# Second cross-attention: first chunk's maxima in pairs and three key units in its opening; experts in rounds of two couples, five projections ahead

## The edit

- Dense layer: the key unit of the first square layer is made behind the transpose that follows; that of the second is dropped there.
- Second cross-attention, opening: one key unit and 14 clock-keeping matmuls in the normalisation, in place of three units; two units behind the first chunk's scores, where 18 clock-keeping matmuls were (3 stay); the last unit behind the first pair's sums. These three use banks of their own. The scores of a chunk wait only for the keys that they read.
- First chunk: the maximum over the nine key tiles is taken by elementwise maxima between the masks, in place of two reductions. In every chunk the peak goes to TensorE as a broadcast operand of two transposes, in place of a split into two parts, a product with the identity and two matmuls.
- First pair: VectorE takes its remainder in the second chunk, GpSimd before; its sums are no longer cut in two around the transposed maxima.
- Experts: rounds of two couples (two projections, two downs, two transposes) in place of one, five projections ahead in place of four, the fifth in the bank that held the gating's scores.
- The loads of the first five couples start when the last key unit is made, in place of when the latents' keys are.

```diff
 KEY_UNITS = 2 * PAIRS
+UNITS_AT_NORM = 1
+AT_NORM = 14
...
 def keys1_bank(k, u):
+    if u >= KEY_UNITS - 3:
+        return (k.psE, k.psC, k.psF)[u - (KEY_UNITS - 3)][:, :]
     return k.psB[:, u % 2 * HALF:u % 2 * HALF + HALF]
...
 def ffn0_scalar(a, k):
...
             a.activation(t.hid[g], t.gate[g], ACT.Gelu).then_inc(t.gelued, 1)
-        keys1_take(a, k, 1)
         if layer == 0:
+            keys1_take(a, k, 1)
             ctx1_rows_scalar(a, k)
...
 def ffn0_tensor(pe, k):
...
             last.then_inc(t.squared, 1)
-        keys1_make(pe, k, 1)
         turn(layer + 1, 0, t.gelued)
+        if layer == 0:
+            keys1_make(pe, k, 1)
     turn(2, 1, t.gelued)
...
 def cross1_pool(pool, k):
...
     c, w = k.c1, k.c1.w
-    for e in range(PAIRS - 2):
+    pool.wait_ge(w.rested, w.before + 1)
+    for e in range(1, PAIRS - 2):
         weigh_rest(pool, w, cross1_pair(c, e), e)
...
 def cross1_vector(v, chain, k):
...
-    v.memset(c.ones.bitcast(F32), 1.0).then_inc(c.ones_ready, 1)
...
-    def masked(j):
-        if j >= 1:
-            v.wait_ge(w.rested, w.before + 2 * j - 2)
-        for g, tiles in enumerate(TILE_GROUPS):
-            n, count = j * GROUPS9 + g, len(tiles)
-            at = slice(tiles[0], tiles[0] + count)
-            v.wait_ge(c.scored, n + 1)
-            v.tensor_tensor(c.pr[j % 2][:, at, :], cross1_score(k, n)[:, 0:count, :],
-                            c.maskb[:, at, None].to_broadcast([P, count, QQ]), ALU.add).then_inc(c.masked, 1)
+    def masked_group(j, g):
+        tiles = TILE_GROUPS[g]
+        n, count = j * GROUPS9 + g, len(tiles)
+        at = slice(tiles[0], tiles[0] + count)
+        v.wait_ge(c.scored, n + 1)
+        v.tensor_tensor(c.pr[j % 2][:, at, :], cross1_score(k, n)[:, 0:count, :],
+                        c.maskb[:, at, None].to_broadcast([P, count, QQ]), ALU.add).then_inc(c.masked, 1)
+    def masked(j, groups):
+        for g in groups:
+            masked_group(j, g)
+    def tops_of_first():
+        pr, tops = c.pr[0], c.tops
+        v.wait_ge(c.masked, 2)
+        chain(v.tensor_tensor(tops, pr[:, 1:3, :], pr[:, 3:5, :], ALU.max))
+        for g in range(2, SCORE_BANKS):
+            masked_group(0, g)
+            v.wait_ge(c.masked, g + 1)
+            chain(v.tensor_tensor(tops, tops, pr[:, 1 + 2 * g:3 + 2 * g, :], ALU.max))
+        masked_group(0, SCORE_BANKS)
+        chain(v.tensor_tensor(tops[:, 0, :], tops[:, 0, :], tops[:, 1, :], ALU.max))
+        v.wait_ge(c.masked, GROUPS9)
+        v.tensor_tensor(c.top, tops[:, 0, :], pr[:, 0, :], ALU.max).then_inc(c.topped, 2)
...
         v.wait_ge(c.topT, j + 1)
-        chain(v.tensor_reduce(c.peak[:, :], topT, AX.X, ALU.max))
-        chain(v.tensor_copy(c.peak_parts[:, 0, :], c.peak[:, :]))
-        chain(v.tensor_tensor(c.peak_parts[:, 1, :], c.peak[:, :], c.peak_parts[:, 0, :].bitcast(F32), ALU.subtract))
-        need(v, c.spread, j)
-        v.tensor_tensor(c.peaks[:, :, :, :].rearrange("p a c q -> p (a c) q"), k.ident[:, None, :].to_broadcast([P, 4, P]),
-                        c.peak_parts[:, :, :].bitcast(F32).rearrange("p a c -> p (a c)")[:, :, None].to_broadcast([P, 4, P]),
-                        ALU.mult).then_inc(c.peaked, 1)
+        v.tensor_reduce(c.peak[:, :], topT, AX.X, ALU.max).then_inc(c.peaked, 1)
...
-    for j in range(CHUNKS):
-        masked(j)
+    masked(0, range(2))
+    tops_of_first()
+    peak_of(0)
+    shift(0)
+    for j in range(1, CHUNKS):
+        if j == 1:
+            masked(j, range(2))
+            weigh_rest(v, w, cross1_pair(c, 0), 0)
+            masked(j, range(2, GROUPS9))
+        else:
+            v.wait_ge(w.rested, w.before + 2 * j - 2)
+            masked(j, range(GROUPS9))
         top_of(j, 0)
...
         peak_of(j)
-        if j >= 1:
-            weigh_invert(v, k, w, 2 * j - 2)
+        weigh_invert(v, k, w, 2 * j - 2)
         shift(j)
...
 def cross1_scalar(a, k):
...
     norm_root(a, q.n)
-    keys1_take(a, k, 3)
+    keys1_take(a, k, UNITS_AT_NORM)
     query_scale(a, k, q)
...
     a.activation(c.latent_rows, k.psA[0:N, :], ACT.Copy).then_inc(c.latents_copied, 1)
+    keys1_take(a, k, 2)
...
         weigh_lead(a, w, cross1_pair(c, second), second)
+        if j == 1:
+            keys1_take(a, k, 1)
         if j >= 2:
...
 def cross1_tensor(pe, k):
...
     c, q, w = k.c1, k.q1, k.c1.w
-    keys1_make(pe, k, 3)
+    keys1_make(pe, k, UNITS_AT_NORM)
+    keep_clock(pe, k, k.psF, AT_NORM)
     norm_turn(pe, k, q.n, k.y, k.psC)
...
             need(pe, c.masked, n - SCORE_BANKS + 1)
-            if n == 0:
-                pe.wait_ge(k.p1.taken, KEY_UNITS)
+            if g == 0:
+                pe.wait_ge(k.p1.taken, 4 * (j + 1) if j < 2 else KEY_UNITS)
             for u, t in enumerate(TILE_GROUPS[g]):
...
         pe.wait_ge(c.peaked, j + 1)
-        for part in range(2):
-            last = pe.matmul(k.psD[:, QQ:2 * QQ], c.ones[:, :], c.peaks[:, part, :, :], start=(part == 0), stop=(part == 1))
+        for e in range(2):
+            last = pe.transpose(k.psD[:, QQ + e * P:QQ + (e + 1) * P], c.peak[:, e:e + 1].to_broadcast([P, P]), k.ident[:, :])
         last.then_inc(c.spread, 1)
...
     scores(0, range(SCORE_BANKS, GROUPS9))
-    keep_clock(pe, k, k.psE, 12)
+    keys1_make(pe, k, 2)
     turn_top(0)
-    keep_clock(pe, k, k.psE, 6)
-    pe.wait_ge(c.ones_ready, 1)
+    keep_clock(pe, k, k.psF, 3)
     spread(0)
...
             weigh_sums(pe, k, w, ended + 1, range(LAST_SCORES_AFTER, K9))
-        weigh_sums(pe, k, w, first, range(0, TOP_AFTER))
+        weigh_sums(pe, k, w, first, range(0, TOP_AFTER) if j > 1 else range(K9))
+        if j == 1:
+            keys1_make(pe, k, 1)
         if j < CHUNKS:
...
             weigh_turn(pe, k, w, ended, 2)
-        weigh_sums(pe, k, w, first, range(TOP_AFTER, K9))
+        if j > 1:
+            weigh_sums(pe, k, w, first, range(TOP_AFTER, K9))
         if j < CHUNKS:
...
-AHEAD = 4
+AHEAD = 5
+RING = 4
+ROUNDS = (COUPLES + 1) // 2
+def round_of(i):
+    return range(2 * i, min(2 * i + 2, COUPLES))
...
 def experts_vector(v, chain, k):
...
         v.wait_ge(t.silued, j + 1)
-        need(v, t.turned, j - 1)
-        v.scalar_tensor_tensor(out=t.hid[j % 2], in0=t.act[j % AHEAD], scalar=t.weight[:, j:j + 1], in1=t.sums[j % AHEAD][:, P:2 * P],
+        need(v, t.turned, j - RING + 1)
+        v.scalar_tensor_tensor(out=t.hid[j % RING], in0=t.act[j % AHEAD], scalar=t.weight[:, j:j + 1], in1=t.sums[j % AHEAD][:, P:2 * P],
                                op0=ALU.mult, op1=ALU.mult).then_inc(t.hidden, 1)
...
         v.wait_ge(t.turned, j + 1)
-        need(v, t.downed, j - 1)
-        v.tensor_copy(t.hT[j % 2], t.turns[j % 2][:, 0:P]).then_inc(t.copied, 1)
-    for j in range(COUPLES + 1):
-        if j < COUPLES:
+        need(v, t.downed, j - RING + 1)
+        v.tensor_copy(t.hT[j % RING], t.turns[j % 2][:, 0:P]).then_inc(t.copied, 1)
+    for j in round_of(0):
+        hide(j)
+    for i in range(ROUNDS):
+        for j in round_of(i + 1):
             hide(j)
-        if j >= 1:
-            copy(j - 1)
+        for j in round_of(i):
+            copy(j)
     fold_vector(v, chain, k, t.fold, k.psE)
...
 def experts_tensor(pe, k):
...
         need(pe, t.hidden, j - AHEAD + 1)
+        if j == AHEAD - 1:
+            pe.wait_ge(t.scored, 1)
         w = k.stream.at(f"e1_{j}")[:, 0:4 * D].rearrange("p (h k n) -> p h k n", h=2, k=KD)
...
         need(pe, t.copied, j - 1)
-        pe.transpose(t.turns[j % 2][:, 0:P], t.hid[j % 2], k.ident[:, :]).then_inc(t.turned, 1)
+        pe.transpose(t.turns[j % 2][:, 0:P], t.hid[j % RING], k.ident[:, :]).then_inc(t.turned, 1)
...
         for h in range(2):
-            last = pe.matmul(k.psE[N * h:N * h + N, 0:D], t.hT[j % 2][:, N * h:N * h + N], w[:, h, :], start=(j == 0),
+            last = pe.matmul(k.psE[N * h:N * h + N, 0:D], t.hT[j % RING][:, N * h:N * h + N], w[:, h, :], start=(j == 0),
                              stop=(j == COUPLES - 1))
...
-    for j in range(COUPLES + AHEAD):
-        if j < COUPLES:
+    for j in range(AHEAD - 2):
+        project(j)
+    for i in range(ROUNDS + 1):
+        for j in range(2 * i + AHEAD - 2, min(2 * i + AHEAD, COUPLES)):
             project(j)
-        if AHEAD - 1 <= j < COUPLES + AHEAD - 1:
-            turn(j - AHEAD + 1)
-        if j >= AHEAD:
-            down(j - AHEAD)
+        if i >= 1:
+            for j in round_of(i - 1):
+                down(j)
+        for j in round_of(i):
+            turn(j)
...
 def allocate(nc, sc, i):
...
     wkh, wkl = (sc.within(weights_region, f"wk_{u}", n * weights_size, [P, KD, INNER], F32R) for n, u in enumerate(("hi", "lo")))
-    spread = sc.within(weights_region, "c1_spread", 3 * weights_size // 2, [P, S], F32R)
     ws = sb("workspace", [P, 8 * S])
...
     c.maskb, c.peak = sb("c1_maskb", [P, K9]), sb("c1_peak", [P, 2])
-    c.peaks = spread[:, 0:HALF].rearrange("p (a c q) -> p a c q", a=2, c=2)
-    c.ones = spread[:, HALF:HALF + P]
```

(12 more changed lines are left out.)

## What the kernel has to compute

```python
def _L1_xattn_ref(x, latents, mask, ...):        # x: 1024 context rows, latents: 64 rows
    xn = layer_norm(x, g_x, b_x)
    ln = layer_norm(latents, g_l, b_l)
    q = jnp.einsum('bnd,de->bne', ln, Wq)        # 16 heads of 64
    kv_in = jnp.concatenate([xn, ln], axis=1)    # 1024 + 64 keys
    kv = jnp.einsum('bnd,de->bne', kv_in, Wkv)
...
    sim = jnp.einsum('bhid,bhjd->bhij', q, k)
    sim = jnp.where(full_mask[:, None, None, :], sim, max_neg)
    attn = jax.nn.softmax(sim, axis=-1)
    out = jnp.einsum('bhij,bhjd->bhid', attn, v)
...
def _L1_ffn_ref(hidden_states, gate_w, gate_bias, expert_gate, expert_up, expert_down, ...):
...
    topk_idx, topk_w = _gate(x, gate_w, gate_bias)       # 8 of 32 experts
    g = jnp.einsum('th,eih->eti', x, expert_gate)
    u = jnp.einsum('th,eih->eti', x, expert_up)
    outs = jnp.einsum('eti,ehi->eth', jax.nn.silu(g) * u, expert_down)
...
    return final.reshape(orig_shape) + shared            # plus a shared MLP of width 256
```

## The kernel as it stood

| | |
|---|---|
| time, median of 3 runs | 303.66 us (303.21 to 303.79) |
| time of the profiled execution | 304.02 us |
| its span, slowest core | 302.2 us (all cores 299.6 to 302.2) |
| TensorE busy | 269.3 us, 89% |
| VectorE busy | 174.9 us, 58% |
| ScalarE busy | 121.5 us, 40% |
| GpSimd busy | 60.8 us, 20% |
| chain that ended last | TensorE 69%, VectorE 20%, issue 5%, ScalarE 3%, DMA 2% |

### Profiler output for the unedited kernel

One profiled execution on the slowest core, in us unless ns is written; L12 is line 12 of the kernel. 1 busy time (PEld: TensorE's weight loads), 2 busy tenths in 40 slices (PEclk: granted clock), 3 DMA queues, 4 the chain that ended last, 5 costly groups with the idle time before them and its releaser, 6 DMA issues.

```text
span 302.2 us, 4841 instructions; the slowest of 8 cores (299.6 to 302.2 us)
## 1 busy us (share of the span) xinstructions
PE 269.3 (89%) x1910; PEld 215.1 (71%) x1910; DVE 174.9 (58%) x357; ACT 121.5 (40%) x206; POOL 60.8 (20%) x55
## 2 busy tenths in 40 slices
PE   7599999999999998989898877798888888979995
PEld 7596789999998656656564767798888668744552
DVE  3697999876631377541125588898862155372333
ACT  1183434445886475441324306064364412251110
POOL 0005999103142100000500003342510020000000
PEclk9889999999999999999999998999999999997999
DMA  6996799964066992246099789620300598000000
GB/s 140 304 342 178 172 240 249 241 169 143 0 175 177 267 308 94 76 155 188 15 291 299 211 250 349 215 69 36 106 1 2 133 309 288 1 2 0 0 2 10
DMA packets 8935, 46.90 MB, mean 155 GB/s; under 512 B 1488, under 2 KB 1744, under 8 KB 5840
## 3 DMA queue, kind: packets, MB, share of 16 engines
q1 hardware_dynamic: 8912, 46.59, 53.5%
HBM read 42.32 MB, written 0.07 MB: 140 GB/s over the span
## 4 chain that ended last, share of the span: by engine, by line
PE 69%; DVE 20%; issue 5%; ACT 3%; DMA 2%; SPq 0%; DVEq 0%; ACTq 0%
PE psA L1035 5%; DVE workspace L1117 4%; PE psE L1485 3%; PE psB L613 3%; PE psA L1229 3%; PE psB L1229 3%; PE psA L74 2%; PE psF L74 2%; PE psF L76 2%; PE psF L75 2%; DMA raw<-in_ctx 2%; PE psA L1471 2%; PE psB L74 2%; PE psE L92 2%; PE psA L105 2%
## 5 line engine op out<-in xcount | busy, mean ns | idle before, releaser
L255 POOL TENSOR_TENSOR pl<-workspace,ph 128x1152 fp32r<-128x1152 f32 x6 | 15.9, 2657 | 53.6 <-ACT ph L249 53.6
L74 PE MATMUL psE<-ctx_hi,ph 128*128 128x258 f32 x68 | 20.0, 295 | 3.2 <-POOL pl L255 1.6
L74 PE MATMUL psF<-ctx_hi,ph 128*128 128x258 f32 x68 | 20.2, 297 | 0.0
L105 PE MATMUL psE<-ident 128*128 128x128 f32 x116 | 17.9, 325 | 1.5 <-POOL ident L377 1.5
L76 PE MATMUL psF<-ctx_hi,pl 128*128 128x258 f32 x68 | 19.2, 283 | 0.0
L75 PE MATMUL psE<-ctx_lo,ph 128*128 128x258 f32 x68 | 19.2, 283 | 0.0
L76 PE MATMUL psE<-ctx_hi,pl 128*128 128x258 f32 x68 | 19.2, 283 | 0.0
L75 PE MATMUL psF<-ctx_lo,ph 128*128 128x258 f32 x68 | 19.2, 282 | 0.0
L105 PEld LDWEIGHTS psE<-ident 128*128 128x128 f32 x116 | 17.4, 240 | 1.5 <-POOL ident L377 1.5
L1117 DVE TENSOR_REDUCE workspace<-workspace 128x128 f32<-128x1152 f32 x8 | 17.3, 2181 | 0.1
L461 DVE TENSOR_TENSOR workspace<-psA,workspace 128x1024 f32<-128x1024 f32 x12 | 14.2, 1220 | 2.8 <-PE psA L76 2.8
(11 more groups left out here) (430 smaller groups left out, 680.1 us busy)
## 6 DMA issues: line engine op xcount, KB each, us to landing
workspace<-workspace SPq DMA_DIRECT2D x32, 128.0 KB, 2.9
turned_e<-in_e SPq DMA_DIRECT2D x3, 768.0 KB, 8.6
probs_e<-in_e SPq DMA_DIRECT2D x3, 768.0 KB, 8.4
rows_e<-in_e SPq DMA_DIRECT2D x3, 768.0 KB, 13.8
slot_b<-in_f_w SPq DMA_DIRECT2D x2, 1024.0 KB, 8.5
probs_h<-in_f_h SPq DMA_DIRECT2D x2, 1024.0 KB, 7.6
rows_h<-in_f_h SPq DMA_DIRECT2D x2, 1024.0 KB, 14.4
weights_e<-in_e SPq DMA_DIRECT2D x2, 768.0 KB, 14.5
```

What stands on the lines that cost most here:

```text
L74: pe.matmul(out, lh, rh, start=start, stop=False)
L105: pe.matmul(bank[:, 0:P], k.ident[:, :], k.ident[:, :], start=True, stop=True)
L255: engine.tensor_tensor(w.pl[e % 2][:, 0:w.tiles, :], pr, w.ph[e % 2][:, 0:w.tiles, :].bitcast(F32), ALU.subtract).then_inc(w.rested, 1)
```

## A guess before measuring

The prediction took a chain between TensorE and VectorE without slack to bound the kernel. Gains of 2.1 us (key units), 2.5 (first chunks) and 2.9 (experts) sum to 7.5; with 0.4 kept back, 296.5 us, range 293.5 to 299.8.

## Timing with the edit

The kernel now needs 2.6% less time.

The changed kernel takes 295.57 us (median of 4 runs, 294.65 to 296.36) against 303.57 us: a ratio of 0.9736, interval 0.9706 to 0.9767. Forecast were 296.5 us.

The account below looks back on a forecast made before the run.

Parts of the forecast that it names:

- the chain has no slack: Where the change acts, a chain passing between TensorE and VectorE sets the end; time removed reaches it nearly whole.
- The key units: Units taken off the chain: 1.5 us for two in the dense layer, 0.6 us in the normalisation; together 2.1 us.
- The first two chunks: Second cross-attention: shorter maxima and peak, less VectorE's remainder of pair 0 in the second chunk; net 2.5 us gained.
- The pairwise maxima: First chunk: maxima run between the masks in place of two 4.16 us reductions; 1.8 us gained.
- The short way to the peak: One-instruction peak: 1.3 us gained in the first chunk; in the second it gives back half the remainder's cost.
- The remainder on VectorE: Second chunk: VectorE takes one remainder of pair 0, a cost of about 1.3 us.
- The fifth projection: Experts: a fifth projection ahead leaves the loop, 0.9 us gained, and shortens TensorE's idle stretch.
- the rounds: Experts: couples in twos save 0.1 us each on the downs, 1.0 us after a dearer tail of 0.4 us.
- The slow clock: Experts, after the gating: a shorter idle stretch spares most of TensorE's half clock (granted 0.50 for 1.7 us); 1.3 us.
- The experts' three terms: Fifth projection 0.9 us, slow clock 1.3 us and couples in twos 1.0 us, entered together as 2.9 us.
- The way to a slower kernel: TensorE, with fewer fillers before the first peak, drops to half clock through the second chunk: 305 us; chance of slower 0.04.
- the 0.4 us kept back for new waits: Whole kernel: 0.4 us taken off the 7.5 us sum of gains for new waits.

## Review

### Why the prediction came true, and which term of it was mis-sized

The kernel went from 303.57 to 295.57 us because four stretches of one chain between TensorE and VectorE got shorter and nothing behind them gave it back. On the median core the change took 1.45 us from the dense layer and 0.62 from the normalisation (key units off the chain), 2.66 from the first two chunks of the second cross-attention, and 2.00 from the experts, 6.8 us together with 0.1 of small differences. Core 4, the slowest of both profiles, which also had a slow clock in the experts before, gained 8.7; it reached the dense layer 1.0 us later than before, so that its span shrank by 7.6.

- **That the chain has no slack** was right. With the first chunk's reductions put back alone, the way from the first scores to the transpose of the maxima took 9.20 in place of 7.78 us, and the second chunk 11.13 as in the changed kernel: nothing was made up behind them. The third chunk took 10.38 us before the change and 10.39 after it.
- **The key units, forecast 1.5 and 0.6 us**, measured 1.45 and 0.62. With the units put back, these two stretches took 29.20 and 4.72 us again. The 1.45 came as about 0.7 us from each of the two square layers. A unit alone takes 1.59 us, but in the second layer a scale of 0.44 us and a Gelu of 0.42 us, which ran while TensorE made the unit, now stand on the chain; in the first layer the unit, 1.39 us behind the transpose, covers VectorE's copy of 0.43 us but outlasts it.
- **The first two chunks, forecast net 2.5 us**, came to 2.66 with different parts. The pairwise maxima gave 1.35 us, forecast 1.8: each of the wide ones took 0.69 us, as long as a mask, and so VectorE ran masks and maxima in turn without a pause after the scores were done. The short way to the peak (one reduction, then two transposes of a broadcast column) gave 1.41 on the median core, forecast 1.3. The four cores that were granted 1.00 there before the change gained 1.26, and the four granted 0.76 gained 1.56 to 2.02, so a slow clock that the prediction did not count is in this term too. In the second chunk the short way gave 1.20, where half of that was forecast: both transposes there wait for VectorE alone. No run put the long way to the peak back alone. The remainder on VectorE cost 1.30 us in the second chunk, as forecast. The Trainium skill, "VectorE: DVE Perf Modes", section "Rules for kernel authors", calls the reduction the slowest operation of VectorE and advises to consider restructuring. The trace agrees: 4.16 us of reductions against five maxima of 0.69, 0.69, 0.69, 0.41 and 0.43 us, 2.91 together, and the three wide ones run before the last mask.
- **The fifth projection, 0.9 us, and the rounds, 1.0 us**, were right: with five ahead and one couple a step the experts took 24.81 us on every core, against 25.67 before on cores at full clock and 23.67 in rounds. A round of two couples takes 1.01 + 0.86 + 0.86 + 0.37 = 3.10 us, two single steps 2 x 1.70. Six such rounds gain 1.8 us. About 0.7 of it went back in the tail, allowed for with 0.4: there the chain shows three copies of 0.30 us that TensorE waits for, and none with one couple a step.
- **The slow clock, 1.3 us, was the step that was mis-sized.** It was read from the slowest core's windows (granted 0.50 for 1.7 us) and entered as a gain of the kernel. It is worth 1.57 us on a core that has it and nothing on the others: before the change one core of eight had it, with the experts of before in the changed kernel four of eight, all after the same 1.78 us of idle TensorE. The fifth projection cut the idle stretch to 0.91 us, and no core of the changed kernel had it. Seven clock-keeping matmuls in front of the first transpose did the same for the experts of before (25.67 us on all eight cores). The experts' three terms, 0.9, 1.3 and 1.0, also add up to 3.2 us, not to the 2.9 that was entered; the median core gained 2.00, core 4 3.57.
- **The way to a slower kernel** that was named, a clock lost through the second chunk, doesn't occur in the changed kernel, but lies close. With the key units back where they were, none of them behind the first sums, TensorE idled for 2.3 us, and six of eight cores lost 1.0 to 2.4 us between the second chunk's subtraction and the third chunk's transpose. With the first remainder on GpSimd TensorE idled for 2.58 us, and five of eight cores lost 1.4 to 1.5 us.

That the time came out 0.9 us from the forecast is in part luck: the sum counted 1.3 us that seven of eight cores did not have to gain, the addition that came out 0.3 us short and the 0.4 us kept back for new waits took half of that out again, and the scatter of up to 2.9 us with which single cores reach the dense layer was in no term.

What stays open: how the 8.0 us of the time divides between the 6.8 us that every core gains and the clock and the start of single cores. The time is that of the last core, a slow stretch adds 1.6 us to some cores in each execution of the experts of before, and the cores reached the dense layer anywhere from 127.5 to 129.7 us before and from 126.9 to 129.8 after, by unchanged instructions. The later start of the experts' first loads was not tested alone.

### What to carry to other kernels

Filler work placed ahead of a short dependent instruction on the same engine is on the chain, even where the engine looks well used. Behind that instruction, or in a later idle stretch, it cost next to nothing here (the first chunk took 7.78 us with two key units in it and 7.77 without, the second 11.13 with one and 11.05 without), and the clock held there. Before a slow clock is counted as a gain, look at the other cores: the slowest core's profile shows the worst case of something that others may not have. When work is handed to an engine off the chain (here the remainder to GpSimd), ask what waits behind it in the next engine's order: with the whole sums and a key unit ahead of the transpose, 1.36 us of VectorE was no price, as with GpSimd TensorE's order ended the second chunk at 11.28 us where VectorE ended it at 11.13. With half of the sums ahead and GpSimd the kernel before took 9.83 us; that order was not run in the changed kernel.

### What the runs showed of the hardware

- The same idle time of TensorE halves the clock on some cores and not on others. In the experts 1.78 us ahead of the first transpose did so on one core of eight in one execution and on four of eight in another. Ahead of the first chunk's transpose of the maxima 2.14 to 2.18 us did so on four of eight, before the change and again with the reductions put back. Ahead of the second chunk's, 2.27 to 2.30 us did so on six of eight with the key units put back, and 2.58 us ahead of that chunk's sums on five of eight with the remainder on GpSimd. In the changed kernel 0.91 us in the experts and 1.02 us in the second chunk did so on none.
- Work of one kind in pairs is cheaper on TensorE than the same work in turn: a round of two couples took 3.10 us, two single steps 3.40. In the chain of waits two downs took 0.86 us together and 0.58 each alone, two transposes 0.37 and 0.26 each, and the projection right after a transpose 1.01 in place of 0.86. The ends of matmuls are modelled in a trace, so the split among the three is less sure than their sum.
- A column broadcast over the free axis can be TensorE's transposed operand: two such transposes spread 256 peaks over the partitions in 0.43 us, in place of three VectorE operations (0.18, 0.17 and 0.70 us) and two matmuls.
